# A clustered-attention transformer kernel: where the split rows of q and k are stored and loaded, and the steps of the k-means chain

**Profiler page.** How to read it: one execution, slowest core, us unless ns; L and a number is a source line. 1 busy time by engine, 2 the same in 40 slices (tenths; PEclk the granted TensorE clock), 3 DMA queues, 4 the chain that set the end, 5 groups by cost and what they waited for, 6 DMA issues and landing times. The chain is left out here.

```text
span 4809.8 us, 70200 instructions
## 1 busy us (share of the span) xinstructions
PE 3411.1 (71%) x26496; PEld 1782.0 (37%) x26516; DVE 3085.3 (64%) x5049; ACT 1827.2 (38%) x3468; POOL 25.5 (1%) x20
## 2 busy tenths in 40 slices
PE   4665895665895665895665793669669876987697
PEld 4554224553224553224554223312332232234223
DVE  5887765887765887764888664367248525833682
ACT  2332463332462332462332470137215521742272
POOL 0000000000000000000000000000000000000000
PEclk7776896776796776796776795879788976988697
DMA  1000101000101000101000100120010001100210
GB/s 55 0 0 0 43 15 45 0 0 0 43 15 45 0 0 0 43 15 45 0 0 0 43 15 0 35 74 24 5 58 25 15 5 68 29 1 5 68 29 5
DMA packets 83489, 104.74 MB, mean 22 GB/s; under 512 B 12112, under 2 KB 50384, under 8 KB 83280
## 3 DMA queue, kind: packets, MB, share of 16 engines
q1 hardware_dynamic: 75024, 88.36, 5.7%
q10 hardware_dynamic: 8256, 13.64, 0.9%
HBM read 45.35 MB, written 39.85 MB: 18 GB/s over the span
## 5 line engine op out<-in xcount | busy, mean ns | idle before, releaser
L283 PE MATMUL ps<-wt,ohp 128*128 128x100 bf16 x8448 | 638.4, 256 | 303.5 <-ACT wt L429 294.7
L724 DVE TENSOR_REDUCE shift_cols_again<-ps 128x1 bf16<-128x1024 f32 x512 | 606.9, 1222 | 219.7 <-PE ps L654 219.5
L724 DVE TENSOR_REDUCE shift_cols<-ps 128x1 bf16<-128x1024 f32 x512 | 606.7, 1222 | 185.6 <-PE ps L654 185.5
L283 PEld LDWEIGHTS ps<-wt,ohp 128*128 128x128 bf16 x8448 | 586.6, 126 | 326.5 <-issue 277.1
L717 ACT ACTIVATE probs<-ps 128x512 f32<-128x512 f32 x1024 | 543.7, 599 | 385.8 <-PE ps L672 384.4
L717 ACT ACTIVATE probs_again<-ps 128x512 f32<-128x512 f32 x1024 | 543.8, 598 | 317.2 <-PE ps L672 315.8
L654 PE MATMUL ps<-ka_again,qa_again 72*128 72x512 bf16 x1024 | 344.0, 423 | 143.8 <-DMA qa_again<-oht 128.2
L654 PE MATMUL ps<-ka,qa 103*128 103x512 bf16 x1024 | 343.4, 423 | 74.6 <-DMA qa<-oht 47.9
L672 PE MATMUL ps<-qa_again,ka_again 104*128 104x512 bf16 x1024 | 349.0, 389 | 12.7 <-ACT probs_again L717 9.3
L341 DVE TENSOR_TENSOR_SCAN prefix<-restart,dist 128x400 f32<-128x400 f32 x352 | 349.1, 992 | 12.1
L672 PE MATMUL ps<-qa,ka 104*128 104x512 bf16 x1024 | 347.6, 388 | 10.0 <-ACT probs L717 9.3
(11 more groups left out here) (301 smaller groups left out, 3621.3 us busy)
## 6 DMA issues: line engine op xcount, KB each, us to landing
split_rows<-q_parts SPq DMA_DIRECT2D x12, 768.0 KB, 5.2
split_rows<-k_parts SPq DMA_DIRECT2D x12, 768.0 KB, 8.5
qa<-split_rows SPq DMA_DIRECT2D x64, 144.0 KB
split_rows<-q_parts_again SPq DMA_DIRECT2D x12, 768.0 KB, 5.2
split_rows<-k_parts_again SPq DMA_DIRECT2D x12, 768.0 KB, 5.2
qa_again<-split_rows SPq DMA_DIRECT2D x64, 144.0 KB
ka<-split_rows ACTq DMA_DIRECT2D x32, 144.0 KB
ka<-split_rows SPq DMA_DIRECT2D x32, 144.0 KB
```

Of the source, the lines that this page charges most:

```text
L283: last = nc.tensor.matmul(out[:, half, at:at + HQ], ohp[:, hf * LANES + 2 * a + u, st * P:(st + 1) * P], flat(wt[:, hf, part * LANES + 2 * ...
L724: nc.vector.tensor_reduce(m["shift_cols"][:, st % 2, 4 * i + t:4 * i + t + 1], at(("max", n)), AX.X, ALU.max, negate=True).then_inc(s["max ...
```

**Old kernel.**

| | before |
|---|---|
| time, median of 3 | 4801.44 us (4800.48 to 4821.64) |
| the profiled execution, time | 4811.47 us |
| its span in the profile | 4809.8 us |
| mean granted TensorE clock | 0.793 |
| TensorE busy | 3411.1 us (71%) |
| VectorE busy | 3085.3 us (64%) |
| ScalarE busy | 1827.2 us (38%) |
| GpSimd busy | 25.5 us (1%) |
| HBM read, written | 45.35 MB, 39.85 MB |

**Reference program.**

```python
hsh = (einsum('bhsd,de->bhse', q, R) > 0)            # 16 bits per token
def step(_, cent):                                   # 10 iterations, 25 clusters
    lab = argmin(sum(abs(data[:, None] - cent[None]), -1), axis=1)
    oh = (lab[:, None] == arange(25)[None, :])
    cnt = oh.sum(0)
    new = oh.T @ data / maximum(cnt, 1)[:, None]
    return where((cnt > 0)[:, None], new, cent)
...
cs = softmax(centroids @ k.T * scale)                # top 32 keys of each cluster
improved = cs[label], its top 32 keys replaced by softmax(q @ k_top.T * scale) * mass
x = layernorm(x + (improved @ v) @ W_o)
x = layernorm(x + mixture_of_experts(x))
# second layer
q, k, v = (layer_norm(x) @ W + b for each); q, k = rope(q), rope(k)
x = layernorm(x + block(x, softmax(q @ k.T / sqrt(8)) @ v))
x = layernorm(x + channel_mix(x))
```

**Patch.** q's rows are kept in DRAM once, and the load broadcasts them over the combinations; k's are still kept three times. In the first layer the stores are issued in the k-means stage, and the loads of the first two head groups in the table stage. project1 is gone: its work is done at the head of the second attention's stage, in halves of 512 columns, k first, with the two casts on ScalarE; the second attention no longer loads label and bias rows. In k-means the chain of centroids has 11 VectorE steps and not 13, with three steps on GpSimd that keep an empty cluster's centroid, and the table has 4 and not 6, the high half of an f32 word being read as the bf16 part.

```diff
 project0, block.sync
-            sp.wait_ge(s["q_split"], 4)
-            for other in range(PARTS):
-                sp.dma_start(m["rows"][0, :, other]..., m["q_parts"][:])
-            sp.wait_ge(s["k_split"], 4)
-            for other in range(PARTS):
-                sp.dma_start(m["rows"][1, other]..., m["k_parts"][:])
-            sp.wait_ge(s["rows_kept"], 16 * 2 * PARTS)
 kmeans
+        @block.sync
+            for part in range(PARTS):
+                sp.dma_start(m["q_rows"][:, part]..., m["q_parts"][:, part, :])
+            for other in range(PARTS):
+                sp.dma_start(m["k_rows"][:, other]..., m["k_parts"][:])
+            sp.wait_ge(s["rows_kept"], 16 * 2 * PARTS)
...
-                step(nc.vector.tensor_scalar(t[:, 0], sd[:, 1], 1.0, None, ALU.max))
+                step(nc.vector.tensor_scalar(t[:, 0], sd[:, 1], 1.0, None, ALU.max), s["counts_ready"])
...
-                step(nc.vector.tensor_tensor(t[:, 3], sd[:, 0], t[:, 2], ALU.subtract))
+                dve.wait_ge(s["kept_sum"], KEPT_STEPS * nth)
+                step(nc.vector.tensor_tensor(t[:, 3], m["kept_sum"][:, 2], t[:, 2], ALU.subtract))
                 step(nc.vector.tensor_tensor(t[:, 4], t[:, 3], t[:, 1], ALU.mult))
-                step(nc.vector.tensor_tensor(t[:, 5], m["q_hi"][:], t[:, 4], ALU.add))
-                step(nc.vector.scalar_tensor_tensor(out=t[:, 6], in0=sd[:, 1], scalar=0.0, in1=cent[:, u, :], op0=ALU.is_equal, op1=ALU.mult))
-                step(nc.vector.tensor_tensor(cent[:, u, :], t[:, 5], t[:, 6], ALU.add))
+                step(nc.vector.tensor_tensor(cent[:, u, :], m["q_hi"][:], t[:, 4], ALU.add))
...
-                step(nc.vector.tensor_tensor(lane_sum[:], two[:, 0], two[:, 1], ALU.add))
...
-                step(nc.vector.tensor_copy(parts[:, 0], lane_sum[:]))
-                step(nc.vector.tensor_tensor(rest[:], lane_sum[:], parts[:, 0], ALU.subtract))
-                step(nc.vector.tensor_copy(parts[:, 1], rest[:]))
-                step(nc.vector.tensor_tensor(parts[:, 2], rest[:], parts[:, 1], ALU.subtract), s["parts_ready"])
+                step(nc.vector.tensor_tensor(words[:, 0], two[:, 0], two[:, 1], ALU.add))
+                step(nc.vector.tensor_tensor(words[:, 1], words[:, 0], high_half(words[:, 0:1])[:, 0], ALU.subtract))
+                step(nc.vector.tensor_tensor(words[:, 2], words[:, 1], high_half(words[:, 1:2])[:, 0], ALU.subtract), s["parts_ready"])
...
+        @block.gpsimd
+                pool.wait_ge(s["counts_ready"], nth)
+                nc.gpsimd.tensor_tensor(kept[:, 0], t[:, 0], sd[:, 1], ALU.subtract)
+                nc.gpsimd.tensor_tensor(kept[:, 1], kept[:, 0], cent[:, u, :], ALU.mult)
+                nc.gpsimd.tensor_tensor(kept[:, 2], sd[:, 0], kept[:, 1], ALU.add)
 cluster_tables
+        @block.sync
+            for g in range(2):
+                for i in range(QUADS):
+                    for c in range(2):
+                        sp.dma_start(*q_source(m, qa, g, i, c))
+                    sp.dma_start(*k_source(m, ka, g, i))
+            ... (oht rows after oht_ready, bias rows after bias_ready, then one wait for all)
 attention, not masked: block.sync
+                for part, (ready, count) in enumerate(((s["high_ready"], 2), (s["mid_ready"], 2), (s["low_ready"], 2))):
+                    sp.wait_ge(ready, count)
+                    for other in range(PARTS):
+                        sp.dma_start(m["k_rows"][part, other], m["k_parts"][:, part, :])
+                sp.wait_ge(s["k_kept"], 16 * (1 + PARTS * PARTS))
+                for g in range(2): for i in range(QUADS):
+                        sp.dma_start(*k_source(m, ka, g, i))
 block.scalar
+                high(0); high(1); mid(0); high(2); mid(1); high(3)
+                act.dma_start(m["q_rows"][:, 0], m["q_parts"][:, 0, :])
+                mid(2); mid(3)
+                act.dma_start(m["q_rows"][:, 1], m["q_parts"][:, 1, :])
+                act.wait_ge(s["low_ready"], 4)
+                act.dma_start(m["q_rows"][:, 2], m["q_parts"][:, 2, :])
+                act.wait_ge(s["q_kept"], 16 * PARTS)
+                for g in range(2):
+                    for i in range(QUADS): act.dma_start(*q_source(m, qa, g, i, 0))
+                    for i in range(QUADS): act.dma_start(*q_source(m, qa, g, i, 1))
 block.vector
+                rope(0); rope(1); rest(0); rope(2); rest(1); low(0); low(1); rope(3); rest(2); rest(3); low(2); low(3)
+                vaug <- v + bias, then v_ready
-def project1(nc, m, ps):
```

More of the change, by code:

```diff
@@ L421, in _, with keep @@
             nc.vector.memset(oh[:, :, :, SHIFT_ROW:SHIFT_ROW + 1], 0.0)
+        @block.gpsimd
+        def _(pool):
+            sd, t, kept = m["sd"], m["small"], m["kept_sum"]
+            def keep(u, nth):
+                pool.wait_ge(s["counts_ready"], nth)
+                nc.gpsimd.tensor_tensor(kept[:, 0], t[:, 0], sd[:, 1], ALU.subtract).then_inc(s["kept_sum"], 1)
+                pool.wait_ge(s["kept_sum"], KEPT_STEPS * (nth - 1) + 1)
+                nc.gpsimd.tensor_tensor(kept[:, 1], kept[:, 0], cent[:, u, :], ALU.mult).then_inc(s["kept_sum"], 1)
+                pool.wait_ge(s["kept_sum"], KEPT_STEPS * (nth - 1) + 2)
+                nc.gpsimd.tensor_tensor(kept[:, 2], sd[:, 0], kept[:, 1], ALU.add).then_inc(s["kept_sum"], 1)
+            with nc.gpsimd.Fori(0, KM_ITERS) as it:
+                keep(0, it * 2 + 1)
+                keep(1, it * 2 + 2)
         @block.scalar
@@ L551, in find_top @@
                 step(nc.vector.tensor_scalar(m["nmax"][:, 0:1], m["top"][:, 0:1], -SCALE, None, ALU.mult), s["top_ready"])
-                step(nc.vector.tensor_scalar(bias[:, g, :], src, m["thr"][:, 0:1], m["outside"][:, 0:1], ALU.is_gt, ALU.mult))
+                step(nc.vector.tensor_scalar(bias[:, g, :], src, m["thr"][:, 0:1], m["outside"][:, 0:1], ALU.is_gt, ALU.mult), s["bias_ready"])
             def keep(g):
@@ L583, in attention @@
 def attention(nc, m, ps, masked):
-    qa, ka, oht, bias, vaug, probs, osb, rows = m["qa"], m["ka"], m["oht"], m["bias"], m["vaug"], m["probs"], m["osb"], m["rows"]
+    qa, ka, oht, bias, vaug, probs, osb = m["qa"], m["ka"], m["oht"], m["bias"], m["vaug"], m["probs"], m["osb"]
     HALVES, PAIRS, COLS = 2, 2, SEQ // 2
@@ L589, in attention @@
     SEEN = ROWS - 1 if masked else SPLIT_ROWS
+    SHIFT = SEEN
+    FIRST = 0 if masked else 32
+    PER_HEAD = 5 if masked else 3
     searched = {}
@@ L610, in attention, with made_at, load @@
         out_at = ps[:, 3584:4096]
+        def made_at(side, c, n):
+            return ps[:, (4 * side + 2 * c + n) * COLS:(4 * side + 2 * c + n + 1) * COLS]
+        sides = (("k_parts", m["kT"], m["yT"]), ("q_parts", m["qT"], flat(m["y"][:])))
         @block.sync
         def _(sp):
-            def load(g, sides):
+            def load(g):
                 for i in range(QUADS):
                     loaded = s[("even", "odd")[g % 2] + str(i)]
[L617 to L625, removed]
@@ L627, in _ @@
-            load(0, (0,))
-            load(1, (0,))
+                    for c in range(HALVES):
+                        sp.dma_start(*q_source(m, qa, g, i, c)).then_inc(loaded, 16)
+                    sp.dma_start(*k_source(m, ka, g, i)).then_inc(loaded, 16)
+                    if masked:
+                        sp.dma_start(qa[SPLIT_ROWS:ROWS - 1, g % 2, :, i, :], oht[CPAD * i:CPAD * i + CPAD - 1, g, :].rearrange("p (c q) -> p c q", c=2)).then_inc(loaded, 16)
+                        sp.dma_start(ka[SPLIT_ROWS:ROWS, g % 2, i, :], bias[CPAD * i:CPAD * (i + 1), g, :]).then_inc(loaded, 16)
@@ new lines, in _ @@
+            if not masked:
+                sp.dma_start(ka[SEEN:SEEN + 1], m["onesb"][0:64, :]).then_inc(s["k_kept"], 16)
+                for part, (ready, count) in enumerate(((s["high_ready"], 2), (s["mid_ready"], 2), (s["low_ready"], 2))):
+                    sp.wait_ge(ready, count)
+                    for other in range(PARTS):
+                        sp.dma_start(m["k_rows"][part, other], m["k_parts"][:, part, :]).then_inc(s["k_kept"], 16)
+                sp.wait_ge(s["k_kept"], 16 * (1 + PARTS * PARTS))
+                for g in range(2):
+                    for i in range(QUADS):
+                        sp.dma_start(*k_source(m, ka, g, i)).then_inc(s[("even", "odd")[g] + str(i)], 16)
@@ L635, in _ @@
                     sp.wait_ge(s["scores_ready"], HALVES * TILES * QUADS * g)
-                    load(g + 1, (0, 1))
+                    load(g + 1)
         @block.tensor
@@ L650, in find @@
                 room(("max", n))
-                if c == 0 and t == 0:
-                    pe.wait_ge(s[("even", "odd")[g % 2] + str(i)], 16 * 4 * (g // 2 + 1))
+                if c == 0 and t == 0 and g >= 2:
+                    pe.wait_ge(s[("even", "odd")[g % 2] + str(i)], FIRST + 16 * PER_HEAD)
+                if c == 0 and t == 0 and g < 2 and not masked:
+                    pe.wait_ge(s[("even", "odd")[g % 2] + str(i)], FIRST)
```

(106 more changed lines are left out.)

68 lines of the change are left out of this document (37 added, 31 removed).

**Effect.** Faster: a run takes 3.4% less time than it did.

| | before | after |
|---|---|---|
| time, median of 4 | 4811.28 us (4800.48 to 4821.64) | 4641.77 us (4636.42 to 4652.32) |
| ratio | 1 | 0.9658 (95% interval 0.9636 to 0.9681) |
| span of the profiled execution | 4809.8 us | 4644.0 us |
| mean granted TensorE clock | 0.793 | 0.808 |
| VectorE busy | 3085.3 us | 3012.3 us |

A forecast was written before the change was run, and what follows sets the result against it. The prediction took k-means as paced by VectorE's own chain and the stage boundaries as held by waits for row stores and loads. 30 + 45 + 66 + 40 = 181 us, from 4801 to 4620 us, 8 times in 10 between 4565 and 4680.

The forecast's parts named there:

- four gains of 30, 45, 66 and 40 us: Savings forecast at project0's end, the first attention's start, the second attention's start and in the k-means loop, in that order.
- the term for k-means: k-means loop: four small VectorE steps fewer, about 0.9 us for each of 80 passes, perhaps 0.4 given back: 40 us.
- The way to end slower: k-means: at 1 us per small GpSimd step its chain takes 3.3 us, 0.8 covered; about 4860 us; chance of slower 0.02.
- Stores beside k-means: End of project0: VectorE's 9.3 us wait before k-means falls to about 1.8, 7.5 us gone four times, 30 us.
- Loads beside the tables: Start of the first attention: nearly all of the searches' 47.9 us wait for loaded rows goes, about 45 us.
- Second projection inside the attention: Start of the second attention: first search 15 us earlier in each sequence, a few later waits shrink, 66 us in all.

**Why the time came out as forecast, and which sizes were wrong.**

The forecast was 4620 us within 4565 to 4680, by four gains of 30, 45, 66 and 40 us; measured were 4642 us, where the kernel before takes 4811. All four gains are there, but two sizes were wrong, in opposite directions, and two losses were not foreseen. That the sum still came within 22 us is in part luck: k-means gave 45 us more than its term, the second projection 52 us less.

**The main cause is the shorter k-means chain, and it was sized at half.** The step that failed is the term for k-means: four small VectorE steps of about 0.22 us gone from each of 80 passes, less 0.4 us for an event, a wait and GpSimd's side chain, 40 us. Putting both old chains back cost 88.6 us, and k-means' own time over the four sequences went from 1243.7 back to 1328.7 us, that of the kernel before. The chain of a pass lost 0.74 us (centroids 0.20, table 0.54), so the give-back was less than forecast. Another 0.25 us of idle time before the table and the distance sums went with it. The forecast held those waits fixed. They end on TensorE and ScalarE work, and TensorE had a granted clock of 0.77, not 0.73 before, and needed 198 us and not 209 for the same matmuls of one k-means. The clock can be only part of it: in the kernel with the centroids' old chain back, one k-means of 20 passes had a clock of 0.70 and took 320.2 us, another had 0.77 and took 316.3, which is 0.2 us a pass for 0.07. By that estimate the rise from 0.73 to 0.77 is worth some 0.1 us a pass, and the rest of the 0.25 us stays open. Nor does a shorter pass always bring a higher clock: that kernel's pass was shorter than the old one, and one of its four k-means had 0.70 all the same. With only the centroids' old chain back the kernel was 27.6 us slower, so by difference the table's two steps are worth about twice the centroids' two.

**The way to end slower did not come.** It was that GpSimd's three steps, which now run beside VectorE's chain, would outlast it, on the condition of 1 us for a small step there; the steps took 0.23 to 0.27 us, and VectorE paused 0.16 us for the event and 0.14 us for the result.

**Stores beside k-means: 30 us forecast, 33 found.** With the stores put back in the projection's stage, waited for as before but with q written once, the kernel was 22.1 us slower, and the way from the projection's sign bits to the first centroids 19 us longer over the four sequences. So about 14 of the 33 us are left for writing less (q's rows once and not three times), which the forecast had not told apart from moving the stores. The stores cost k-means nothing (1246.5 us without, 1243.7 with).

**Loads beside the tables: 45 us forecast, 35.5 found before the first search and 11 until its first row of shifts, 46.5 in all.** That size was right for the start of the stage, but 15 us were lost again later in the same attention (from its first reduction to its last copy it grew by 3.9 us in spite of the 11), so 32 us were kept. The forecast did not look at the loads of the third and fourth head groups, which the change had also altered. They now repeat q's rows by a leading broadcast of three; issues take up to 2.5 us and not 0.59, the row of shifts (each row's largest score, which the scores wait for) issued behind them lands up to 5.1 us after its issue and not 1.6, TensorE idles, and steps of 24.1 us take 25.5 to 27.7. In the three longest of these the clock also fell to half for 3.4 us. One broadcast load in place of two left the kernel's time as it was (4642.2 us) and took 8 us off this attention in the trace; three plain loads, the most DMAs of all, brought 24.1 us back in 7 of 8 steps and the attention to 854.3 us from 871.9. So the shape of the source is the main cause, and the number of DMAs a small part at most. In the kernel's time the plain loads gave 4634.8 us, too little to tell from 4641.8.

**Second projection inside the attention: 66 us forecast, 14 kept.** This is the second step that failed: it added up the way to the first search, at 15 us a sequence, and behind it expected only a few shorter waits. The way from the stage's first matmul to the first search fell from 39.4 to 30.1 us, 9.3 us and not 15: VectorE's part took 16.5 us, not 13, the last store 4.7, not 3, the first load 5.1, not 4. With 3.1 us less until the first row of shifts the gross gain is 50 us for the four sequences. Then 36 us went in the steps that follow: the granted clock fell to half for about 7 us in many steps, and those steps took 27.3 us where 24.1 are usual. (The 14 us are those of the profiled pair; over seven profiles of kernels with this attention its time lay between 884 and 902 us, 900.1 in the pair.) Scores of the same duration at full clock (379 ns in the median for 104 as for 73 rows) now contract over 73 rows, since the label and bias rows are no longer loaded. With zeros in 31 added rows these falls were gone in all four passes, the second attention took 863.4 us and not 900.1, and the kernel was 20.2 us faster, writing the zeros included. The forecast took fewer rows as neutral, which they are for a matmul's duration and not for the clock. That a single small-contraction matmul takes as long as a full one is also what the Trainium skill states (TensorE: Matmul & The Clock Gate, in its table on why this matters for kernels), and this trace agrees. The Trainium skill (TensorE: Matmul & The Clock Gate, on what is actually happening) also lets the clock follow how busy TensorE has been. By busy time alone (22.85 us of a 24 us step in both kernels at full clock) the two would not differ here; the runs do, so in this attention the rows count as well, or something that goes with them.

When the clock falls with the same 73 rows stays open: 4 of 28 passes had no fall after their first 75 us, but those four had begun with 41 to 58 us at half clock, where passes with 104 rows began with 32 to 36. Nor are more rows a full guard: the three falls in the first attention came at 104 rows, each in a step where TensorE had waited for the row of shifts.

**What to carry to other kernels.**

In a loop paced by one engine's chain of small dependent steps, count the steps: four fewer were worth 85 us here (two from the centroids' chain, two from the table's), about half of the 170 us, and the waits on the other engines shrank with them. When a change moves or reshapes loads, look at what is issued behind them on the same queue, and try plain copies where a DMA's source has a broadcast as its outermost dimension. After the change, compare the granted clock of the steady steps as well as their waits: work that was dropped because it "costs no time" may have kept the clock up.

**What the hardware showed that was not expected.**

- Rows of zeros in a matmul's contraction changed the granted clock: after its first 75 us the second attention had no fall in 8 passes with 104 rows (4 of them padded with zeros) and falls in 24 of 28 with 73, at the same number of matmuls and the same 379 ns for one at full clock.
- Behind loads that repeat their source rows by a leading broadcast, an issue took 1.8 to 2.5 us; behind three plain ones for the same bytes it took 0.59 us.
- GpSimd's two-input steps on 128 x 25 elements took 0.23 to 0.27 us, near VectorE's 0.18 us.
- Forty loads on one queue delayed a 4 KB row: copied at 1201.3 us, issued at 1210.3, and the scores that wait for it began at 1216.1.
